# A transformer layer with attention and experts: two programs made one, with weights, norm and choice of experts moved

## The chip, the cores and the metric

The kernel runs on one core of a Trainium2 chip. The metric is device microseconds of one execution, the median of three runs. Times inside an execution come from the hardware profiler and count from the start of its span.

## What is computed

One sequence of 1024 tokens with 256 features passes through attention (16 heads of 128, rotary positions, causal mask) and then through a layer of 16 experts, two per token, with one shared expert. Both are followed by a residual sum and a layer norm without weights.

```python
x = _layernorm(x + attention(x))                  # q, k, v per head; rope; softmax; sum of o @ w_ao
logits = flat @ router_w.T
_, topk_idx = jax.lax.top_k(logits + router_bias, 2)
# combine: the softmax scores of the two chosen experts, divided by their sum
for e in range(16):
    h = silu(flat @ Wu[e]) * (flat @ Wg[e])
    out = out + combine[:, e:e + 1] * (h @ Wd[e])
out = out + silu(flat @ Su) * (flat @ Sg) @ Sd    # shared expert, hidden width 256
x = _layernorm(x + out)
```

## The kernel before

Every product is taken in three parts: each operand is split into a high part (rounded to the product format, by ScalarE or VectorE) and a low part (the rest, by a subtraction), and TensorE adds high by high, high by low and low by high. The helper `three` (lines 78 to 80) does this, so most products show those lines.

The kernel is two programs, `attention` and `experts`, each a block in which every engine has its own written order of instructions and waits on semaphores. Buffers of the first are given back before the second takes its own; a few are handed over (the residual sum `r_acc`, and `x_place`, which holds the rotary tables first and the normed rows later).

**Attention.** `attend_walk` runs each engine over 16 heads of 8 steps, one per 128 query rows, and three steps more. In step i TensorE makes the scores of tile i (line 665), turns the probabilities of tile i-2 (line 682), and in between projects q and k of the next head and the output of the head before; the products with the values come at steps 6 and 2. VectorE takes the row maximum (line 536), ScalarE the exponential (447), ScalarE copies a turned bank out as high part (438) and VectorE subtracts for the low part (549). The bank of the values product goes the same way (425 and 523) and into the output product, which VectorE adds to `r_acc` (503). GpSimd does the rotation (354, 358), after a swap of halves by a DMA of SP, and the low parts of K, Q and the weights (339). In head 15 nothing is left to project for a next head.

**Experts.** VectorE takes the norm statistics in two halves of 512 tokens (1139), ScalarE the root, VectorE five short steps (1123 to 1127) and the normed rows `x1` (1153). TensorE turns them (1341), ScalarE and VectorE split them into `x1T` (1003, 1133), TensorE makes the router logits of both halves (banks G, then turned at 1349), and VectorE chooses two experts for all 1024 tokens at once (1174 to 1189). From the ranks TensorE makes, VectorE works out a place for each token and choice (1194 to 1208). GpSimd then writes the rows to their places in memory, 8 row writes of 128 rows for each choice, 16 in all:

```python
        pool.wait_ge(place_ready, 1)
        pool.wait_ge(consts_f, 6)
        for k in range(2):
            if k == 1:
                pool.wait_ge(x1_copied, NT)
            for t in range(NT):
                nc.gpsimd.indirect_dma_start(rows_in, bass.IndirectOffsetOnAxis(ap=place[:, k, t:t + 1], axis=0),
                                             xa[k][:, t], None).then_inc(scattered, 16)
```

SP waits for all 16 and reads the rows back in tiles of 128, all of one expert. TensorE goes through 31 tiles with the weights of the expert that a packed list names, after it has waited for the shared expert's sums, for all 18 weights (`parted`) and for the list. The results are written to memory by row (982), read back, scaled, added and normed.

The weights are 18 blocks of 128x768: two halves of the shared expert and 16 experts. SP loads them into four buffers `raw` (three DMAs each), ScalarE copies the high part (`high`, line 993), VectorE subtracts for the low part (`low`, 1160). All of this lies in the second program; VectorE does `low` 0 to 2 ahead of the choice, 3 behind it, and the others among the shared expert's work, the last four at the end:

```python
        for i in range(14, NE):
            low(i)
```

The shared expert's products (`up_gate`, `down`) fill TensorE beside that.

## Time and profile before

| | |
|---|---|
| runs | 628.25, 629.55 and 626.5 us; median 628.25 |
| the profiled execution | 629.11 us, its span 627.1 us |
| granted clock, mean over the span | 0.949 |
| busy: TensorE, VectorE, ScalarE, GpSimd | 550.5, 439.0, 372.2, 344.1 us |
| last product of head 15 with the values begins | 481.5 us |
| first instructions of the second program | 490.8 us |
| first row write of the scatter | 519.1 us |
| first tile of TensorE | 548.2 us |
| last tile out | 599 us |

An engine is named in rows as PE (TensorE), PEld (its weight load), DVE (VectorE), ACT (ScalarE), POOL (GpSimd) and SP (SyncE, here only DMAs). A row of a timeline has the start, the duration, the engine, the line of the kernel, the operation with what it writes and reads, a count, and in brackets the idle time ahead of it and what ended it. DMA transfers have rows in the chain alone.

### The profile page before, as it was taken

How to read it: one execution, taken by the hardware profiler on the slowest of the kernel's cores; microseconds unless marked ns; L12 is line 12 of the kernel's file. 1: busy time of each engine (PE TensorE's matmuls, PEld its weight loads, DVE VectorE, ACT ScalarE, POOL GpSimd, SP SyncE). 2: the span in 40 equal slices, each digit the busy share in tenths (PEclk: the TensorE clock that was granted, in tenths of full speed). 3: DMA queues.
4: the chain of work that ended last, by engine and by line, in shares of the span. 5: the costliest groups of instructions: out<-in, count | busy, mean ns of one | idle time of the engine just before them, and what ended most of it. 6: DMA issues, size and time to landing. Idle time of an engine off the chain costs nothing. (4 is left out here: it accounts for less than half of the span.)

```text
span 627.1 us, 10624 instructions
## 1 busy us (share of the span) xinstructions
PE 550.5 (88%) x3403; PEld 488.2 (78%) x3403; DVE 439.0 (70%) x1056; ACT 372.2 (59%) x836; POOL 344.1 (55%) x305
## 2 busy tenths in 40 slices
PE   6699999999999999999999999999998286499920
PEld 5588888989888989888898888898887255389920
DVE  3756867786877668676867786776875777846646
ACT  3465757565756557575757575665854445457744
POOL 3785574748465846656484658575520106436652
PEclk9989999999999999999999999999998778779975
DMA  7413131422223131313232222312130327745443
GB/s 226 100 35 94 34 77 43 101 69 59 60 68 76 34 93 35 76 35 94 53 77 67 74 61 50 76 34 60 36 34 1 103 85 225 212 112 178 152 140 111
DMA packets 62212, 52.53 MB, mean 84 GB/s; under 512 B 14048, under 2 KB 51952, under 8 KB 62160
## 3 DMA queue, kind: packets, MB, share of 16 engines
q1 hardware_dynamic: 59360, 45.43, 28.1%
q0 software_dynamic: 2256, 6.17, 2.7%
q8 instruction: 29, 0.48, 0.3%
q10 hardware_dynamic: 544, 0.26, 0.1%
q14 instruction: 23, 0.19, 0.1%
HBM read 23.76 MB, written 11.30 MB: 56 GB/s over the span
## 5 line engine op out<-in xcount | busy, mean ns | idle before, releaser
L354 POOL TENSOR_TENSOR swapped<-swapped,x_place 128x512 f32<-128x512 f32 x62 | 80.4, 1296 | 127.6 <-DMA swapped<-flat 127.6
L438 ACT ACTIVATE PT_diag<-turn 128x128 fp32r<-128x128 f32 (+3 forms) x128 | 55.7, 436 | 101.2 <-PE turn L682 101.1
L549 DVE TENSOR_TENSOR PT_diag<-turn,PT_diag 128x128 fp32r<-128x128 f32 (+3 forms) x128 | 61.9, 484 | 73.3 <-ACT PT_diag L438 73.2
L447 ACT ACTIVATE probs<-probs,neg_max 128x128 f32<-128x128 f32 (+7 forms) x128 | 99.3, 776 | 16.9 <-DVE neg_max L536 15.1
L536 DVE CUSTOM_DVE_ANT_0 probs<-S,mask 128x128 f32<-128x128 f32 (+7 forms) x128 | 95.7, 748 | 9.8 <-PE S L668 9.8
L682 PE MATMUL turn<-ident_a,probs 128*128 128x128 f32 x576 | 88.5, 277 | 7.0 <-ACT probs L447 6.6
L358 POOL TENSOR_TENSOR rotated<-rotated,swapped 128x512 f32<-128x512 f32 x62 | 82.0, 1323 | 9.3 <-POOL swapped L354 0.5
L682 PEld LDWEIGHTS turn<-ident_a,probs 128*128 128x128 f32 x576 | 67.9, 142 | 16.3 <-ACT probs L447 8.8
L665 PE MATMUL S<-KT,QT 128*128 128x512 f32 (+1 forms) x192 | 67.8, 353 | 1.1 <-DVE neg_max L536 1.1
L666 PE MATMUL S<-KT,QT 128*128 128x512 f32 (+1 forms) x192 | 64.0, 346 | 0.0
L668 PE MATMUL S<-KT,QT 128*128 128x512 f32 (+1 forms) x192 | 56.1, 346 | 0.0
L339 POOL TENSOR_TENSOR KT<-rotated,KT 128x512 fp32r<-128x512 f32 x32 | 41.3, 1290 | 22.9 <-ACT KT L420 22.8
L438 ACT ACTIVATE PT_full<-turn 128x512 fp32r<-128x512 f32 x64 | 38.3, 598 | 23.6 <-PE turn L682 22.6
L549 DVE TENSOR_TENSOR PT_full<-turn,PT_full 128x512 fp32r<-128x512 f32 x64 | 43.9, 686 | 4.3 <-ACT PT_full L438 4.3
L982 POOL DMA_INDIRECT rows_out<-out_rows,targets x31 | 29.7, 959 | 31.1 <-ACT out_rows L1075 29.9
L339 POOL TENSOR_TENSOR QT<-rotated,QT 128x512 fp32r<-128x512 f32 x32 | 42.3, 1323 | 5.5 <-ACT QT L420 4.9
L665 PEld LDWEIGHTS S<-KT,QT 128*128 128x128 f32 x192 | 37.2, 194 | 5.5 <-POOL QT L339 1.4
L80 PE MATMUL O<-PT_diag,V 128*128 128x512 f32 (+3 forms) x128 | 41.4, 323 | 0.0
L79 PE MATMUL O<-PT_diag,V 128*128 128x512 f32 (+3 forms) x128 | 41.2, 322 | 0.0
L78 PE MATMUL O<-PT_diag,V 128*128 128x512 f32 (+3 forms) x128 | 40.8, 319 | 0.0
L666 PEld LDWEIGHTS S<-KT,QT 128*128 128x128 f32 x192 | 36.4, 189 | 4.2
L78 PE MATMUL C<-w_v,xT_hi 128*128 128x256 f32 x112 | 33.6, 300 | 4.6 <-POOL w_v L339 4.3
(258 smaller groups left out, 1623.3 us busy)
## 6 DMA issues: line engine op xcount, KB each, us to landing
swapped<-flat SPq DMA_DIRECT2D x128, 128.0 KB, 2.4
x_rows<-rows_in SPq DMA_DIRECT2D x31, 128.0 KB, 2.2
rows_in<-zero_row SPq DMA_DIRECT2D x15, 256.0 KB, 3.3
raw_v<-L_attn_w_av SPq DMA_DIRECT2D x16, 128.0 KB, 2.5
raw_o<-L_attn_w_ao SPq DMA_DIRECT2D x16, 128.0 KB, 2.6
raw<-L_ffn_Wu SPq DMA_DIRECT2D x16, 128.0 KB, 2.6
raw<-L_ffn_Wg SPq DMA_DIRECT2D x16, 128.0 KB, 2.9
raw<-L_ffn_Wd SPq DMA_DIRECT2D x16, 128.0 KB, 3.5
```

Source lines behind the costliest of these rows:

```text
L78: eng.matmul(out, a[0], b[0], start=start, stop=False)
L339: nc.gpsimd.tensor_tensor(lo, raw, hi.bitcast(F32), ALU.subtract).then_inc(ready, 1)
L354: nc.gpsimd.tensor_tensor(swapped[slot][:], swapped[slot][:], sin[:, half * W:(half + 1) * W], ALU.mult).then_inc(sin_done, 1)
L358: nc.gpsimd.tensor_tensor(dst[:], dst[:], swapped[slot][:], ALU.add).then_inc(rope_sum, 1)
L438: nc.scalar.activation(out, turn_ps[k % 2][:, 0:n * P].rearrange("p (a b) -> p a b", a=n), ACT.Copy).then_inc(turn_hi, 1)
L447: nc.scalar.activation(probs[:, i % 4, 0:w], probs[:, i % 4, 0:w], ACT.Exp, scale=-1.0, bias=neg_max[:, i:i + 1], accum_out=row_sum[:, i:i ...
L536: nc.vector.tensor_tensor_reduce(out=probs[:, i % 4, 0:w], in0=S_ps[i % 2][:, 0:w], in1=mask[:, T - w:T], scale=-1.0, scalar=-MASKED, op0= ...
L549: nc.vector.tensor_tensor(turned_place(1, (i - 2) % NT, part)[0], turn_ps[k % 2][:, 0:n * P].rearrange("p (a b) -> p a b", a=n), hi.bitcas ...
L665: pe.matmul(S_ps[i % 2][:, a:b], q[0], KT[0][s][:, a:b], start=True, stop=False)
L666: pe.matmul(S_ps[i % 2][:, a:b], q[0], KT[1][s][:, a:b], start=False, stop=False)
L668: ins = pe.matmul(S_ps[i % 2][:, a:b], q[1], KT[0][s][:, a:b], start=False, stop=True)
L682: ins = pe.transpose(turn_ps[k % 2][:, a * P:(a + 1) * P], probs[:, tile % 4, kt * P:(kt + 1) * P], ident[:])
```

## The change

- One program: `attention` only hands its arguments on, and `experts` contains both stages in one block. Buffers of the first stage (`early`) and of the second are given the same addresses; ScalarE's copy of a weight waits for the reader of what lay there before. The buffers `flat` and `swapped` of the rotation lie in the place of the second copy of the normed rows.
- Weights: three raw buffers in place of four. SP loads the first three at the first steps of head 14 and the others after its walk. The low part is GpSimd's work now, not VectorE's. `WEIGHTS_AT` puts weights 0 to 10 behind steps of heads 14, 15 and the three last steps, on ScalarE and GpSimd; ScalarE has the others at places in its expert order, GpSimd right after its walk and ahead of the scatter.
- Router tables are loaded in head 12 and turned at steps 3 to 5 of head 15; GpSimd's constants are made in head 15; tables of ScalarE are brought in by a Sqrt and a Silu on a spare column.
- Norm: the first half's statistics are taken while the last product with the values runs.
- Choice: each half has its own logits bank, turn and choice (`choose`). Row maximum and shifted scores move behind the list. The shared expert's products take new places in the order.

The diff, cut to its core; functions that only moved into the one program are left out:

```diff
+WEIGHTS_AT = {(H - 2, 4): 0, (H - 2, 6): 1, (H - 1, 1): 2, (H - 1, 2): 3, (H - 1, 3): 4, (H - 1, 4): 5,
+              (H - 1, 5): 6, (H - 1, 6): 7, (H - 1, 7): 8, (H, 0): 9, (H, 1): 10}
...
     cos, sin = x_place[:, 0:T], x_place[:, T:2 * T]
+    inner = xa[1][:].rearrange("p t m -> p (t m)")
+    flat = [inner[:, s * W:(s + 1) * W] for s in range(2)]
+    swapped = [inner[:, (2 + s) * W:(3 + s) * W] for s in range(2)]
...
+    raw = [sb(f"raw{s}", [P, RAW]) for s in range(3)]
...
+    with ExitStack() as early:
+        def sa(name, shape, dt=F32):
+            return early.enter_context(nc.sbuf_tensor(name, shape, dt))
...
+    weights = sb("weights", [P, NE, 2, RAW], F32R)
+    w_all = [weights[:, :, n] for n in range(2)]
...
+    rw_ps, rank_ps = C_ps[:], Y_ps[1][0]
+    flat_ps = [U_ps[1], G_ps[1]]
+    TX, UG, HT, DN = Y_ps[0], U_ps, G_ps, Y_ps[1]
...
-        sp.dma_start(rw[:], router_w).then_inc(router_in, 16)
-        sp.dma_start(bias[:], router_b.rearrange("(o e) -> o e", o=1).to_broadcast([P, E])
-                     ).then_inc(router_in, 16)
...
+        def load_weights(i):
+            e, cols = i - NS, slice(i * F, (i + 1) * F)
+            if i < NS:
+                load(su[0:1, :, cols], sg[0:1, :, cols], sd[0:1, cols, :], i)
+            else:
+                load(wu[e:e + 1], wg[e:e + 1], wd[e:e + 1], i % 3)
...
+        def step(f, p, fs, i):
+            at = f if isinstance(f, int) else 1
+            if at == H - 4 and i == 0:
+                sp.dma_start(rw[:], router_w).then_inc(router_in, 16)
+                sp.dma_start(bias[:], router_b.rearrange("(o e) -> o e", o=1).to_broadcast([P, E])
+                             ).then_inc(router_in, 16)
+            if at == H - 2 and i < 3:
+                load_weights(i)
+            if i in PROJECTED and at + 1 < H:
+                swap("qk".index(PROJECTED[i][0]), rotation_no(f, PROJECTED[i]))
...
+
+        sp.dma_start(rows_in[:, M:M + 1].rearrange("(j p) o -> p (j o)", p=P).bitcast(I32), spare[:],
+                     allow_slow_non_contiguous=True
+                     ).then_inc(rows_zeroed, 16)
+
+        for i in range(3, NE):
+            sp.wait_ge(parted, i - 2)
+            load_weights(i)
...
+        def low_weights(i):
+            low(raw[i % 3][:], w_all[0][:, i], w_all[1][:, i], weights_hi, i + 1, parted)
...
+                low_qk(f + 2, fs % 2)
+            if at == H - 1 and i == 0:
+                nc.gpsimd.memset(ones[:], 1.0).then_inc(zero_f, 1)
+                nc.gpsimd.memset(below[:], 1.0).then_inc(zero_f, 1)
+                nc.gpsimd.memset(chosen_b[:], 0.0).then_inc(zero_f, 1)
+                nc.gpsimd.memset(upto[:], 1.0).then_inc(zero_f, 1)
+                pool.wait_ge(zero_f, 4)
+                nc.gpsimd.affine_select(out=below[:], in_=below[:], compare_op=ALU.is_ge, fill=0.0, base=-1,
+                                        pattern=[[1, P]], channel_multiplier=-1).then_inc(consts_f, 1)
+                nc.gpsimd.affine_select(out=upto[:], in_=upto[:], compare_op=ALU.is_ge, fill=0.0, base=0,
+                                        pattern=[[1, E], [-1, E]], channel_multiplier=0).then_inc(consts_f, 1)
+                nc.gpsimd.iota(iota_i[:], pattern=[[1, E]], base=0, channel_multiplier=0).then_inc(consts_f, 1)
+                nc.gpsimd.iota(tile_i[:], pattern=[[1, NPACK]], base=-3, channel_multiplier=0
+                               ).then_inc(consts_f, 1)
+            if at == H - 1 and i == 2:
+                pool.wait_ge(cos_done, 4 * H)
+                for k in range(2):
+                    nc.gpsimd.iota(xa[k][:, :, M:M + 1].bitcast(I32), pattern=[[P, NT], [0, 1]], base=k * T,
+                                   channel_multiplier=1).then_inc(consts_f, 1)
+            if (at, i) in WEIGHTS_AT:
+                low_weights(WEIGHTS_AT[(at, i)])
...
+        attend_walk(pool, step)
+        for i in range(len(WEIGHTS_AT), NE):
+            low_weights(i)
         pool.wait_ge(place_ready, 1)
         pool.wait_ge(consts_f, 6)
+        pool.wait_ge(rows_zeroed, 16 * (H + 1))
         for k in range(2):
...
+        def high_weights(i):
+
+
+            if i == 0:
+                act.wait_ge(values_full, 2 * (H - 2))
+            if i == 2:
+                act.wait_ge(v_full, 2 * H)
+            if i == 3:
+                act.wait_ge(v_split, H // 2)
+                act.wait_ge(qk_split, H - 1)
...
+            if i == 15:
+                act.wait_ge(values_full, 2 * H)
+            if i == 17:
+                act.wait_ge(max_ready, NT * H)
+            act.wait_ge(w_in[i % 3], 48 * (i // 3 + 1))
+            nc.scalar.activation(w_all[0][:, i], raw[i % 3][:], ACT.Copy).then_inc(weights_hi, 1)
+
+        def high_out(f, g):
+            act.wait_ge(values_full, 2 * f + g + 1)
+            nc.scalar.activation(OT[0][:, g * W:(g + 1) * W], O_ps[:], ACT.Copy).then_inc(o_hi, 1)
...
+            if (at, i) in WEIGHTS_AT:
+                high_weights(WEIGHTS_AT[(at, i)])
+            if at == H - 1 and i == NT - 1:
+                nc.scalar.activation(warm[:, 0:1], row_sum[:, 0:1], ACT.Sqrt)
...
+        def flat_copy(w):
+            act.wait_ge(flat_full, w + 1)
+            nc.scalar.activation(flat_logits[w][:], flat_ps[w][0:E, :], ACT.Copy).then_inc(flat_copied, 1)
+
         roots(0)
-        high(0)
-        high(1)
+        high_weights(11)
+        high_out(H - 1, 1)
         turned_high(0)
         turned_high(1)
+        flat_copy(0)
         roots(1)
-        high(2)
-        high(3)
+        nc.scalar.activation(warm[:, 1:2], row_sum[:, 1:2], ACT.Silu)
+        high_weights(12)
         turned_high(2)
         turned_high(3)
-        for w in range(NW):
-            act.wait_ge(flat_full, w + 1)
-            nc.scalar.activation(flat_logits[w], flat_ps[w][0:E, :], ACT.Copy).then_inc(flat_copied, 1)
+        silu_of(0)
+        flat_copy(1)
+        hidden_of(0)
+        for i in range(13, 16):
+            high_weights(i)
+        silu_of(1)
+        for i in range(16, NE):
+            high_weights(i)
+        hidden_of(1)
         for t in range(NT):
             act.wait_ge(x1_ready, t + 1)
             nc.scalar.activation(xa[1][:, t, 0:M], xa[0][:, t, 0:M], ACT.Copy).then_inc(x1_copied, 1)
...
+            if at == H - 1 and i == GT:
+                dve.wait_ge(rw_turned, 1)
+                turned = rw_ps[:, 0:MC * E].rearrange("p (c e) -> p c e", c=MC)
+                ordered(nc.vector.tensor_copy(rwT[0][:], turned))
+                nc.vector.tensor_tensor(rwT[1][:], turned, rwT[0][:].bitcast(F32), ALU.subtract
+                                        ).then_inc(rw_ready, 1)
...
+        def statistics(h):
             for t in range(h * GT, (h + 1) * GT):
                 ins = nc.vector.bn_stats(stats[:, t], y[:, t])
             ordered(ins)
             variances(h)
...
+        def choose(h):
+
+            rows = slice(h * GT, (h + 1) * GT)
+            got = flat_ps[h][:, 0:GT * E].rearrange("p (t e) -> p t e", t=GT)
+            dve.wait_ge(logits_full, h + 1)
+            nc.vector.tensor_copy(logits[:, rows], got).then_inc(logits_taken, 1)
+            nc.vector.tensor_tensor(biased[:, rows], got, per_expert(bias[:], GT), ALU.add).then_inc(logits_taken, 1)
+            dve.wait_ge(logits_taken, 2 * h + 2)
+            for t in range(h * GT, (h + 1) * GT):
+                ins = nc.vector.max(top[:, t], biased[:, t])
+            ordered(ins)
+            for t in range(h * GT, (h + 1) * GT):
+                ins = nc.vector.max_index(top_i[:, t], top[:, t], biased[:, t])
+            ordered(ins)
+            ordered(nc.vector.tensor_copy(top_f[:, rows], top_i[:, rows]))
+            for k in range(2):
+                ins = nc.vector.tensor_tensor(chosen[:, k, rows], per_expert(iota[:], GT),
+                                              per_token(top_f[:, rows, k], GT), ALU.is_equal)
+            ordered(ins)
+            nc.vector.tensor_tensor(chosen_b[:, rows], chosen[:, 0, rows], chosen[:, 1, rows], ALU.add
+                                    ).then_inc(chosen_ready, 1)
+
...
+        statistics(0)
+        inverses(0, 0)
+        low_out(H - 1, 1)
+        normed(0)
+        dve.wait_ge(recip_ready, 2 * H)
+        add_out(2, C_ps[:], 4 * H - 1)
+        add_out(3, S_ps[0][:, W:T], 4 * H)
+        dve.wait_ge(o_added, 4 * H)
+        statistics(1)
+        turned_low(0)
+        turned_low(1)
+        inverses(1, 1)
+        normed(1)
+        dve.wait_ge(router_in, 32)
+        dve.wait_ge(consts_f, 6)
+        nc.vector.tensor_copy(tile_f[:], tile_i[:])
+        ordered(nc.vector.tensor_copy(iota[:], iota_i[:]))
+        choose(0)
         turned_low(2)
         turned_low(3)
...
+        gate(0)
+        choose(1)
+        hidden_low(0)
         dve.wait_ge(ranks_full, 1)
...
-        hidden_low(0)
         hidden_low(1)
-        for i in range(5, 10):
-            low(i)
         gate(2)
-        gate(3)
-        for i in range(10, 12):
-            low(i)
         hidden_low(2)
-        hidden_low(3)
...
         nc.vector.tensor_copy(packed[:], packed_f[:]).then_inc(owner_ready, 1)
-        for i in range(12, 14):
-            low(i)
+        gate(3)
+        hidden_low(3)
+        ordered(nc.vector.tensor_reduce(small[:, 0], logits[:], AX.X, ALU.max))
+        nc.vector.tensor_tensor(score[:], logits[:], per_token(small[:, 0], NT), ALU.subtract).then_inc(shifted, 1)
...
-        for i in range(14, NE):
-            low(i)
...
+            if at == H - 1 and i == 3:
+                chunk_read(4 * H)
+                pe.wait_ge(router_in, 32)
+                for c in range(MC):
+                    ins = pe.transpose(rw_ps[:, c * E:(c + 1) * E], rw[:, c * P:(c + 1) * P], ident[0:E, 0:E])
+                ins.then_inc(rw_turned, 1)
+            if at == H - 1 and i == 5:
+                pe.wait_ge(rw_ready, 1)
...
+        turned(0)
+        flat_logits_of(0)
+        up_gate(0)
+        logits_of(0)
+        turned(1)
         flat_logits_of(1)
...
-        up_gate(0)
+        logits_of(1)
+        pe.wait_ge(logits_taken, 4)
+        up_of(1, 0)
         pe.wait_ge(consts_f, 6)
 
-        pe.wait_ge(chosen_ready, 1)
+        pe.wait_ge(chosen_ready, 2)
```

The rest of VectorE's place list, the shared expert's arithmetic, the tiles and the end of the kernel are as before.

## Rows read from the trace of the kernel before

**Rows 1.** The timeline of TensorE from 475 to 482: start us, us, engine, line, operation.
```profile
475.95 0.95 PE L682 MATMUL turn<-ident_a,probs 128*128 128x128 f32 x7 [1.96 <-ACT probs L447]
...
477.41 0.42 PE L80 MATMUL O<-w_o,OT 128*128 128x256 f32 x1
...
481.53 0.47 PE L78 MATMUL O<-PT_full,V 128*128 128x512 f32 x1 [0.46 <-DVE PT_diag L549]
```

**Rows 2.** The timeline of ScalarE, head 15 and the table load at 512.
```profile
463.67 0.59 ACT L425 ACTIVATE OT<-O 128x512 fp32r<-128x512 f32 x1
...
475.70 0.18 ACT L447 ACTIVATION_READ_ACCUMULATOR probs<-probs,neg_max 128x1 f32 x1
476.62 0.60 ACT L438 ACTIVATE PT_full<-turn 128x512 fp32r<-128x512 f32 x1 [0.73 <-PE turn L682]
...
486.39 0.60 ACT L425 ACTIVATE OT<-O 128x512 fp32r<-128x512 f32 x1 [5.73 <-PE O L80]
...
512.14 1.28 ACT L1008 ACT_TABLE_LOAD   x1
...
513.44 0.60 ACT L1008 ACTIVATE silu<-U 128x512 f32<-128x512 f32 x1
```

**Rows 3.** The chain that ended last, in order of time: start us, us, what.
```profile
504.73 0.43 PE G L78
...
518.59 0.18 DVE place L1208
...
519.06 1.16 POOL rows_in L976
...
526.22 0.96 POOL rows_in L976
...
527.48 0.96 POOL rows_in L976
...
538.46 2.56 POOL rows_in L976
...
541.33 3.41 DMA rows_in<-xa,place
544.75 2.00 DMA x_rows<-rows_in
546.76 1.42 issue
```

**Rows 4.** The timeline of VectorE behind the last head.
```profile
490.83 1.40 DVE L1139 BATCH_NORM_STATS2 stats<-r_acc 128x6 f32<-128x256 f32 x4 [0.33 <-PEq L1455]
...
500.31 0.17 DVE L1123 RECIPROCAL small<-small 128x4 f32<-128x4 f32 x1
...
501.32 1.38 DVE L1153 TENSOR_SCALAR x_place<-r_acc,mean_var,small 128x256 f32<-128x256 f32 x4
...
510.34 0.27 DVE L1174 TENSOR_TENSOR biased<-Y,bias 128x128 f32<-128x128 f32 x1
...
515.11 0.16 DVE L1194 TENSOR_SCALAR small<-iota 128x8 f32<-128x8 f32 x1
...
543.67 3.55 DVE L1160 TENSOR_TENSOR w_all<-raw,w_all 128x768 fp32r<-128x768 f32 x4
```

**Rows 5.** Groups by line of ScalarE, 450 to 628: busy us, mean ns, idle before.
```profile
L993 ACT ACTIVATE w_all<-raw 128x768 fp32r<-128x768 f32 x18 | 14.8, 842 | 9.7 <-DMA raw<-L_ffn_Wd 6.3 <-DMA raw<-L_ffn_Sd 3.3
```

**Rows 6.** Groups by line of GpSimd over the whole span.
```profile
L339 POOL TENSOR_TENSOR w_qk<-raw_qk,w_qk 128x512 fp32r<-128x512 f32 x16 | 20.6, 1285 | 6.4 <-DVE w_qk L474 4.8 <-DVE w_qk L509 1.6
L339 POOL TENSOR_TENSOR w_o<-raw_o,w_o 128x256 fp32r<-128x256 f32 x16 | 11.9, 742 | 2.7 <-DVE w_o L517 2.7
```

**Rows 7.** The timeline of GpSimd at the change from head 14 to 15.
```profile
456.34 1.29 POOL L354 TENSOR_TENSOR swapped<-swapped,x_place 128x512 f32<-128x512 f32 x1 [6.55 <-DMA swapped<-flat]
```

**Rows 8.** DMA issues by kind: KB each, median us from issue to landing.
```profile
rows_out<-out_rows,targets POOLq DMA_INDIRECT x31, 2.4
...
raw<-L_ffn_Sd SPq DMA_DIRECT2D x2, 128.0 KB, 2.8
```

962 lines of the change are left out of this document (439 added, 523 removed).

## Prediction

> **What bounds the kernel now.** I read the page first (TensorE busy nearly throughout until slice 32 of 40, then ragged), then the chain that ended last, then the timelines of the four engines from head 14 to the first expert tile, since all that is edited lies there. Heads 0 to 13, the 31 tiles and the tail keep their instructions and order; I count them as unchanged.
>
> Three stretches follow each other between head 15 and the tiles.
> - The last head. It is a chain over TensorE, ScalarE and VectorE: TensorE stands idle 1.96 us at 475.95 and its level falls soon after (256 columns take 0.42 us at 477.41) [rows 1]. The last product with the values starts at 481.53 and is out at 486.36; the copy of its bank follows at 486.39 [rows 1, 2]. I call 486.36 V and count from it.
> - From V to the list of places: 518.59, V+32.2 [rows 3]. Norm statistics of both halves begin at 490.83 [rows 4]; the router products run at the lower level, 512 columns in 0.43 us at 504.73, which is 1.2 GHz [rows 3].
> - The scatter: 16 row writes by GpSimd from 519.06, the last issued at 541.33 and landed at 544.75; then rows are read until 546.76, and 1.42 us follow in which the chain names nobody [rows 3]. What ends them is seen on VectorE: its last four weight splits end at 547.22 [rows 4], and TensorE waits for all 18 splits and then reads the tile list before it touches a tile.
>
> **Part 1: work added to heads 14 and 15.** Eleven of 18 expert weights are now split there: ScalarE copies the high part (0.84 us, some 0.75 each where they follow one another [rows 5]), GpSimd subtracts. GpSimd's subtraction of 768 columns is in no row; 256 columns take 0.74 and 512 take 1.29 [rows 6], so 1.83 by the line through both, with 1.29 (no growth) and 1.93 (one and a half times) as ends. I take 1.85.
>
> SP's new issues: router tables ahead of a swap in head 12, three loads of three DMAs (about 0.45 us per issue) ahead of the swaps of head 14. The swaps come 1 to 2 us later; GpSimd sits idle 6.55 us before the last swap of that head [rows 7], and the K half that waits longest has some 2.5 us until its score, so I cost this at nothing (up to 1 us if that cover is gone). GpSimd's constants (1.8 us) now stand ahead of the last K subtraction of head 15, which then ends about 462.7, still ahead of its score at 464.1; nothing again, 1.85 per split if not.
>
> ScalarE is what costs. The split at step 6 of head 14 pushes a bank copy and the first copies of head 15: TensorE reaches step 2 of head 15 about 0.6 late. Split 3 stands ahead of the copy of the values bank at 463.67 [rows 2]; that copy moves to 465.1, so the output product behind it is 1.4 late. At step 5 TensorE now also waits for the turned router weights, which VectorE finishes after its step 4 work: 0.95 more, 2.3 late in all. The last exponential ends not at 475.88 [rows 2] but near 478.8, 2.9 late. Behind it stand split 8 (0.75) and the Sqrt moved forward, which brings a table load of 1.28 (the size of the one at 512.14) and itself 0.2: 2.2 us, less the 0.73 us that ScalarE idled before 476.62 [rows 2]. The copy of 476.62 comes at 480.95, 4.3 late, and the transposes, copies and subtractions behind it keep their spacing: splits 9 and 10 fall in ScalarE's idle time. So V = 490.65, 4.3 late. Ends: 1.4 (only what stands directly on that copy) and 8.2 (nine splits and the Sqrt, nothing hidden).
>
> On the table load: the rows show the load at 512.14 right behind ScalarE's copies and its first use at 513.44, 0.02 us after the load [rows 2]. The Trainium skill (ScalarE: Activation LUTs, What ACT_TABLE_LOAD costs) puts a drain of 1380 ns on top of 1283 ns; by that the sum would be 1.4 us higher. The trace has the load and no such gap, so the sum goes by 1.28.
>
> **Part 2: from V to the second half's router logits.** The first half's statistics and root are done before V. After V: bank copy, subtraction, output product as before; VectorE norms the first half (1.38) in between, so the last add ends at V+4.3 instead of V+4.15. Statistics of the second half (1.40 and two short steps [rows 4]): V+6.4. Two subtractions of 512 columns, 1.3: V+7.7. TensorE has then idled 3.6 us, so the six router products go at the lower level, 0.43 each as at 504.73 [rows 3], and 0.35 of tail: V+10.6; 1.6 us at the higher level is the other end. Now a wait appears that the old order did not have: the second root stands on ScalarE behind the copy of these logits. Copy 0.6, root 0.2, five short steps 1.0 (500.31 to 501.32), norm 1.38 [rows 4]: V+13.9, where the old order had its second norm at V+16.3. Queued behind that root are VectorE's norm, TensorE's second turn and all that follows. Constants 0.3, choice for half the rows 2.2 (the whole takes 4.0, from 510.34 to 514.3 [rows 4], less the two score steps that leave, then somewhat over half because the steps are short): V+16.4. The subtractions of the second half come after the choice: V+17.7. Its router product: 2.2 (1.6 and 2.95 as ends), V+20.0, where it was V+22.5.
>
> From there: copy, transposes, choice of the second half V+23.4, ranks 0.7, the place list 3.65 (515.11 to 518.77 [rows 3, 4]): V+28, that is 518.6, no later than now.
>
> **Part 3: the splits that are left.** The scatter does not start then. On GpSimd the splits 11 to 17 stand ahead of it in order, and ScalarE's copies 13 to 17 come only after the hidden copy, at V+21.1. Copy 0.84, three subtractions at 1.85: 13 is done at V+23.8, 14 at V+25.6, 15 at V+27.5. With three raw buffers, load 16 waits for 13: its three DMAs are issued within 0.95 and the last lands 2.8 later, as the first loads of this kind do [rows 8]: V+27.6. Copy and subtraction: V+30.3. Load 17 waits for 14, lands V+29.4; copied V+30.25, subtracted V+32.15. The scatter starts 0.3 later: 490.65 + 32.45 = 523.1, 4.0 later than 519.06. With 1.29 per subtraction it is some 1.8 less.
>
> **Part 4: the scatter and the tiles' start.** Two issues without disturbance are 1.265 apart (526.22 to 527.48); 15 such gaps are 19.0, and the rows show 22.3: 3.3 us sit in a few long issues [rows 3]. They lie beside VectorE's splits and the weight loads, and neither is left there; VectorE's gates, hidden subtractions and owner list are. I keep 0.7. Last issue 542.8 (now 541.33). Landing: 3.4 now [rows 3], 2.4 for row writes with no weights on the queues [rows 8]; I take 2.7. Rows read 2.0: 547.5 against 546.76. Then TensorE starts at once, as the 18 splits and the list are long done: 547.7 against 548.18 (546.76 and 1.42). The cover for the rest of the shared expert is the scatter itself: its sums end near 542; if it were gone, each microsecond past 547 counts in full.
>
> **Sum.** 4.3 late at V, 0.3 won from V to the scatter, 2.6 in the scatter, 0.7 in landing, 1.2 at the first tile (together 4.8 won): 0.5 won. The profiled execution took 629.11 (span 627.1 and 2.0 around it); 628.6 after. It stood 0.86 above the median of the runs, so 627.8 on that scale. A measurement of this kernel tells about 0.5%, 3.1 us, from no change: this is no change.
>
> **Rivals.**
> - Faster: the last head hides most of the copies. ScalarE idles over 3 us between 463 and 476, and the copies may fall into that. Then V is 2 late instead of 4.3, and if TensorE keeps its higher level in both router products another 1.75 go: 4.05 less, 623.7, own range 622.3 to 626. Against it: a split in order blocks a copy that is ready, and only the part before a wait hides it.
> - Slower: the clock. In the last head TensorE now waits twice for about 2 us, and one wait of 1.96 was followed by some 3.2 us at the lower level [rows 1]. Two more such stretches, in front of and in the last product with the values, cost half their length each, 1.7: 3.4 more, 631.2, own range 630 to 634. It decides once the extra lower-level time on the chain is over some 7 us. For it: the router products at 1.2 GHz after an idle time [rows 3]; against: V's own product ran at the higher level after the earlier fall.
> - The scatter's long issues stay: they would then be the writes' own. All but 0.7 of the 3.3 comes back, 2.6 more: 630.4. Against it: none of the 31 row writes of the tiles is long. The Trainium skill (SBUF — State Buffer, Who interferes with whom) says that a VectorE tensor_tensor with two SBUF inputs contends with GpSimd's reads, and infers that it leaves the writing of descriptors alone; by that VectorE's splits were not the cause, and the time is this rival's. The long issue at 538.46 [rows 3] lies beside two of VectorE's splits, which speaks the other way, but beside the last weight loads too.
>
> **How the numbers follow.** Chances: forecast 0.39 (own range 626 to 630.2), faster 0.31, clock 0.17, long issues 0.13. Below 625.1 lies 0.7 of the faster case and 0.04 of the forecast's lower edge: 0.26. Above 631.4 lies half of the clock's, and 0.07 from the upper ends of the terms of part 1 in the other two: 0.16. The rest, 0.58, is within 0.5%. The range 623.0 to 632.2 leaves out 0.1 of the faster case's tail and 0.08 of the slower ones.
>
> **What would show it.** In the changed kernel's trace: the copy of the last values bank at 490 to 491 (part 1); the second norm about 14 us behind it, the root just ahead of it waiting on ScalarE's logits copy (part 2); GpSimd's first row write released by its own split 17 and not by the place list, near 523 (part 3); 16 row writes with hardly a long one, and the first tile within 0.3 us of its rows (part 4). Wrong it would be if the first row write follows the list at once, if a wait on a weight load holds ScalarE in the last head (load 5 has the least room, under 0.5 us), or if the tile stage changes.

## The result, and the profile of the changed kernel

The changed kernel takes 630.9 us (median of 15 runs, 628.9 to 634.7), the kernel before 626.6 (15 runs beside them, 625.5 to 629.6): ratio 1.0071, 95% interval 1.0057 to 1.0085. It is 4.4 us slower, 0.7%. Forecast were 627.8 us and no change.

The profiled execution of the changed kernel has a span of 629.8 us (631.58 with what lies around it), only 2.7 over the one before. The rest is hidden in heads that the change does not touch: in the execution before, three of the heads 0 to 13 took 29.2 to 29.7 us where the others took 28.9, in the one after none. So every stretch below is counted from the first exponential of head 14 (128 columns). It starts at 428.48 before, and after at 426.64, in the timeline of ScalarE:

```profile
426.64 0.40 ACT L713 ACTIVATE probs<-probs,neg_max 128x128 f32<-128x128 f32 x1
```

| counted from there, us | before | after | forecast for the term | measured |
|---|---|---|---|---|
| copy of the last values bank (V) | 57.91 | 65.08 | +4.3 | +7.2 |
| V to the first row write | 32.67 | 35.24 | -0.3 | +2.6 |
| first row write to the last | 22.27 | 19.39 | -2.6 | -2.9 |
| last row write to the first tile's copy | 7.63 | 5.54 | -1.9 | -2.1 |
| sum: first tile's copy | 120.48 | 125.25 | -0.5 | +4.8 |

Each number is the difference of two starts in the timelines: V at 486.39 before [rows 2] and 491.72 after, the first row write at 519.06 [rows 3] and 526.96, the last at 541.33 [rows 3] and 546.35, the first tile's copy on ScalarE at 548.96 and 551.89. The 4.8 us agree with the 4.4 us of whole runs; what follows the first copy takes 77.9 us against 78.1.

The chain that ended last, after (start us, us, what):

```profile
458.64 5.80 DMA raw<-L_ffn_Wd
...
480.27 1.28 ACT L727
...
516.07 3.55 DVE chosen L1044 x2
...
546.35 2.56 DMA rows_in<-xa,place
548.93 2.13 DMA x_rows<-rows_in
551.11 0.70 PE S L1457 x2
```

Three things stand on it that did not before. A load of an expert's weights ends at 464.4, and ScalarE waits for it in the middle of the last head. The table load stands behind the last exponential. And VectorE spends long times on the choice and the place list: the same compares, `chosen`, take 0.36 us for two in choice(0) and 3.54 here.

Who waits for what in the last head shows in the timelines of ScalarE and TensorE (start us, us, engine, line, operation, in brackets the idle time before it and what ended it):

```profile
464.54 0.84 ACT L687 ACTIVATE weights<-raw 128x768 fp32r<-128x768 f32 x1 [2.08 <-DMA raw<-L_ffn_Wd]
465.29 0.58 ACT L691 ACTIVATE OT<-O 128x512 fp32r<-128x512 f32 x1
...
479.40 0.85 ACT L687 ACTIVATE weights<-raw 128x768 fp32r<-128x768 f32 x1
480.27 1.28 ACT L727 ACT_TABLE_LOAD   x1
481.57 0.20 ACT L727 ACTIVATE warm<-row_sum 128x1 f32<-128x1 f32 x1
481.68 0.58 ACT L704 ACTIVATE PT_full<-turn 128x512 fp32r<-128x512 f32 x1
...
491.72 0.60 ACT L691 ACTIVATE OT<-O 128x512 fp32r<-128x512 f32 x1 [1.35 <-PE O L79]
```

```profile
466.74 0.55 PE L77 MATMUL O<-w_o,OT 128*128 128x256 f32 x1 [2.54 <-DVE OT L904]
...
483.13 1.94 PE L1257 MATMUL turn<-ident_a,probs 128*128 128x128 f32 x8 [2.11 <-DVE PT_full L930]
```

The copy of the values bank, the counterpart of 463.67 in [rows 2], stands behind split 3, and split 3 behind its load. TensorE gets the output product 2.54 us after it had nothing else to do, and behind both idle times shown it runs at the lower level. The copy behind the last exponential starts at 481.68, which is 55.04 from the first exponential of head 14 where it was 48.14 [rows 2]: 6.9 us late.

VectorE and GpSimd behind the last head, from their timelines:

```profile
503.92 1.81 DVE L1077 CAST tile_f<-tile_i 1x40 f32<-1x40 int32 x1
...
507.60 0.36 DVE L1044 TENSOR_TENSOR chosen<-iota,top_f 128x64 f32<-128x64 f32 x2
...
515.08 0.95 DVE L1042 CAST top_f<-top_i 128x32 f32<-128x32 uint32 x1
516.07 3.54 DVE L1044 TENSOR_TENSOR chosen<-iota,top_f 128x64 f32<-128x64 f32 x2
...
520.81 1.38 DVE L1087 TENSOR_SCALAR small<-iota 128x8 f32<-128x8 f32 x1 [0.34 <-PE S L1426]
522.22 0.29 DVE L1088 TENSOR_TENSOR scratch<-S,small 128x128 f32<-128x128 f32 x1
522.54 0.29 DVE L1090 TENSOR_REDUCE tiles<-scratch 128x16 f32<-128x128 f32 x1
522.86 1.40 DVE L1091 TENSOR_TENSOR scratch<-upto,tiles 128x256 f32<-128x256 f32 x1
```

```profile
503.88 1.81 POOL L528 TENSOR_TENSOR weights<-raw,weights 128x768 fp32r<-128x768 f32 x1 [11.62 <-ACT weights L687]
514.17 5.35 POOL L528 TENSOR_TENSOR weights<-raw,weights 128x768 fp32r<-128x768 f32 x3 [8.48 <-ACT weights L687]
520.07 3.92 POOL L528 TENSOR_TENSOR weights<-raw,weights 128x768 fp32r<-128x768 f32 x2 [0.55 <-ACT weights L687]
526.96 1.16 POOL L614 DMA_INDIRECT rows_in<-x_place,place  x1 [2.97 <-DVE place L1101]
```

Each long instruction of VectorE lies beside one of GpSimd's splits: 40 elements take 1.81 us, as long as the split that began 0.04 us earlier. Two instructions beside the last two splits keep their time: a reduction, and the `tensor_tensor` with one of its sources in PSUM (`S`). GpSimd is through with its splits at 523.99 and stands idle for 2.97 us, until the place list: that list, and not split 17, releases the first row write.

### The profile page after: what moved, and what is told of

It is laid out like the page before. It is cut to its first block, busy times and chain, and to the rows that moved or that the text cites. A ratio compares the mean times of both kernels' runs of the same rounds, so it can differ in the third digit from the quotient of the medians.

```text
span 629.8 us, 10591 instructions
## 1 busy us (share of the span) xinstructions
PE 555.5 (88%) x3403; PEld 490.0 (78%) x3403; DVE 430.6 (68%) x1044; ACT 370.5 (59%) x838; POOL 374.0 (59%) x321
## 4 chain that ended last, share of the span: by engine, by line
PE 75%; ACT 6%; DVE 5%; issue 5%; POOL 4%; DMA 3%; SPq 2%; ACTq 0%; DVEq 0%; POOLq 0%
PE turn L1257 10%; PE O L79 7%; PE O L78 7%; PE O L77 6%; PE S L1241 5%; PE S L1243 5%; PE S L1240 5%; PE C L77 4%; PE C L79 4%; PE C L78 4%; PE S L77 4%; PE S L78 4%; PE S L79 4%; POOL rows_in L614 2%; PE turn L77 2%
## 5 line engine op out<-in xcount | busy, mean ns | idle before, releaser
L546 POOL TENSOR_TENSOR xa<-xa,x_place 128x512 f32<-128x512 f32 x62 | 80.3, 1295 | 127.0 <-DMA xa<-xa 127.0
L704 ACT ACTIVATE PT_diag<-turn 128x128 fp32r<-128x128 f32 (+3 forms) x128 | 55.8, 436 | 100.3 <-PE turn L1257 100.2
L713 ACT ACTIVATE probs<-probs,neg_max 128x128 f32<-128x128 f32 (+7 forms) x128 | 99.4, 777 | 12.3 <-DVE neg_max L917 10.5
L550 POOL TENSOR_TENSOR rotated<-rotated,xa 128x512 f32<-128x512 f32 x62 | 82.6, 1332 | 9.3 <-POOL xa L546 0.5
L528 POOL TENSOR_TENSOR weights<-raw,weights 128x768 fp32r<-128x768 f32 x18 | 33.0, 1840 | 32.0 <-ACT weights L687 32.0
L620 POOL DMA_INDIRECT rows_out<-out_rows,spare x31 | 29.7, 959 | 29.6 <-ACT out_rows L816 28.4
```

The source lines that it names most:

```text
L528: nc.gpsimd.tensor_tensor(lo, raw, hi.bitcast(F32), ALU.subtract).then_inc(ready, 1)
L704: nc.scalar.activation(out, turn_ps[k % 2][:, 0:n * P].rearrange("p (a b) -> p a b", a=n), ACT.Copy).then_inc(turn_hi, 1)
L713: nc.scalar.activation(probs[:, i % 4, 0:w], probs[:, i % 4, 0:w], ACT.Exp, scale=-1.0, bias=neg_max[:, i:i + 1], accum_out=row_sum[:, i:i ...
```

## The experiments

The theory has two halves. (1) The last head is late by the wait for load 3, which is issued behind a slow 15.5 KB write of row numbers in 4-byte elements (`rows_in<-spare`, 8.4 us from issue to landing), besides the copies and the table load that were counted. (2) GpSimd's splits hold up VectorE's instructions that go from SBUF to SBUF, and so make the place list late. Rivals: ScalarE's copies alone, and TensorE's lower level. All kernels below start from the changed kernel; ratios are to the kernel before, run beside them.

| kernel | V | place list | first, last row write | first tile | us | ratio, 95% interval |
|---|---|---|---|---|---|---|
| before | 57.9 | 90.1 | 90.6, 112.9 | 120.5 | 626.5 | 1 |
| changed | 65.1 | 99.9 | 100.3, 119.7 | 125.3 | 630.9 | 1.0071 (1.0057 to 1.0085) |
| row numbers later | 61.2 | 97.0 | 97.4, 116.9 | 122.3 | 628.8 | 1.0037 (1.0023 to 1.0051) |
| VectorE's lows | 66.4 | 95.0 | 95.5, 115.4 | 120.8 | 626.6 | 0.9994 (0.9977 to 1.0011) |
| copies on GpSimd | 63.8 | 99.7 | 100.2, 119.6 | 125.0 | 631.6 | 1.0073 (1.0045 to 1.0101) |
| half splits | 66.1 | 99.4 | 100.9, 120.7 | 126.3 | 633.0 | 1.0084 (1.0054 to 1.0113) |
| both edits | 61.2 | 89.8 | 90.2, 110.1 | 115.6 | 622.3 | 0.9925 (0.9903 to 0.9947) |
| table later | 60.3 | 96.5 | 96.9, 116.4 | 121.8 | 627.1 | 1.0010 (0.9993 to 1.0026) |
| quiet end | 59.3 | 86.4 | 86.9, 107.4 | 112.7 | 622.6 | 0.9930 (0.9906 to 0.9953) |
| low parts first | 60.5 | 86.4 | 86.9, 107.1 | 112.5 | 619.5 | 0.9876 (0.9852 to 0.9900) |
| order only | 61.9 | 87.7 | 88.1, 108.5 | 113.9 | 620.3 | 0.9908 (0.9890 to 0.9927) |
| early GpSimd | 60.1 | 89.2 | 89.7, 109.4 | 114.9 | 621.8 | 0.9925 (0.9907 to 0.9943) |

The stretches are from one profiled execution each, counted from the first exponential of head 14 as above.

**Row numbers later.** The write leaves its place ahead of load 3:

```diff
-        sp.dma_start(rows_in[:, M:M + 1]..., spare[:], ...).then_inc(rows_zeroed, 16)
         for i in range(3, NE):
             sp.wait_ge(parted, i - 2)
             load_weights(i)
+            if i == 14:
+                sp.dma_start(rows_in[:, M:M + 1]..., spare[:], ...).then_inc(rows_zeroed, 16)
```

> The changed kernel with one transfer moved: the 15.5 KB write of the row numbers (4-byte elements, 8.4 us from issue to landing) goes out behind load 14 in place of ahead of load 3. Theory of the last head (copies and load 3): ScalarE's wait of 2.08 us for load 3 goes, with it most of TensorE's idle 2.54 us ahead of the second output projection; the last values product ends 1.5 to 2.1 us earlier, and so does the end: about 629.0 against 630.9 of the changed kernel (ratio to before 1.004). Rival (the load is late by its own 384 KB behind the zero rows, or the wait only takes the place of another): under 0.5 us, 630.9.

Measured 628.8. ScalarE's timeline of this kernel has split 3 right behind the exponential:

```profile
462.68 0.19 ACT L713 ACTIVATION_READ_ACCUMULATOR probs<-probs,neg_max 128x1 f32 x1
462.77 0.83 ACT L687 ACTIVATE weights<-raw 128x768 fp32r<-128x768 f32 x1
463.51 0.59 ACT L691 ACTIVATE OT<-O 128x512 fp32r<-128x512 f32 x1
```

The wait is gone, and one moved transfer gives back 2.1 of the 4.4 us. In the two traces V comes 3.9 earlier, 1.8 more than the wait itself. Busy time by stretch (PE, PEld, DVE, ACT, POOL, granted clock, DMA) shows where that may come from; first the changed kernel, then this one:

```profile
465.00:470.00 5.00, 3.26 (x12) 3.00 (x13) 3.41 (x9) 4.50 (x10) 4.53 (x4) 0.67 0.52 147
480.00:485.00 5.00, 2.89 (x16) 2.63 (x15) 2.06 (x5) 3.94 (x7) 3.36 (x2) 0.53 0.60 159
```

```profile
465.00:470.00 5.00, 4.46 (x29) 3.93 (x30) 4.64 (x14) 4.42 (x10) 4.83 (x4) 1.00 0.54 158
480.00:485.00 5.00, 3.40 (x21) 3.02 (x22) 4.77 (x12) 2.70 (x5) 3.64 (x2) 1.00 0.51 133
```

Behind the wait TensorE's granted clock was 0.67 and later 0.53; without it 1.00 in both (1.00 is 2.4 GHz, 0.50 the lower level, 1.2 GHz). Eight turns that took 1.94 us at 483.13 take 1.06. Only the first of the two falls goes with the wait: in the two microseconds from 40 us behind the base the clock is 0.51 to 0.54 in the three kernels that have the wait (changed, VectorE's lows, half splits) and 1.00 in the nine others of the table. The second fall, behind the last exponential, comes and goes. VectorE's lows, which has the wait, stays at 1.00 from 50 to 54 us, and five kernels without the wait fall there (copies on GpSimd, table later, low parts first, order only, early GpSimd). Two kernels of the table, both edits and order only, are the same up to V. In that stretch they have, with the columns as above, first both edits, then order only:

```profile
476.66:480.66 4.00, 1.64 (x16) 1.47 (x15) 1.31 (x3) 3.75 (x6) 1.96 (x2) 1.00 0.43 122
```

```profile
476.24:480.24 4.00, 2.42 (x13) 2.16 (x12) 1.27 (x3) 3.78 (x6) 1.93 (x2) 0.52 0.43 118
```

From the last exponential to V order only takes 13.2 us and both edits 12.5, so this lower level costs 0.7. Another such pair (quiet end and low parts first) takes 10.6 and 11.4. Of the 3.9 us, then, some 2.2 are the wait (TensorE's output product starts 40.1 from the base, against 37.9), 0.7 the lower level right behind it (the next one starts at 43.8, against 40.9), and 1.0 lies between the last exponential and V, where the changed kernel's execution had the lower level and this one had not; that part is not shown to be the wait's. Whole runs give 2.1 us for wait and clock together, between 0.9 and 3.4 by the two intervals.

**VectorE's lows.** GpSimd stops its splits at expert 11; VectorE has 12 to 17 behind the place list, spread over its work for the shared expert. ScalarE's copies 15 to 17 move behind the list with them:

```diff
-        for i in range(len(WEIGHTS_AT), NE):
+        for i in range(len(WEIGHTS_AT), 12):
             low_weights(i)                      # GpSimd
...
         nc.vector.tensor_copy(place[:], place_f[:]).then_inc(place_ready, 1)
         gate(1)
+        low_weights(12)                         # VectorE, and 13 to 17 likewise
         hidden_low(1)
```

> The changed kernel with the low halves of experts 12 to 17 taken by VectorE after the place list (as before had them), in place of GpSimd ahead of it. Theory of the shared port (GpSimd's splits hold up VectorE's instructions in the choice and the place list): the cast of 1.81, the cast of 0.95, the two compares of 3.54 and the two of 1.38 and 1.40 us fall back to 0.17, 0.18, 0.36, 0.16 and 0.43 us; the place list comes 6 to 8 us earlier counted from the last values product; the scatter then shares its time with VectorE's lows and its issues lengthen by some 2.6 us as before had it: net 4 to 5 us, about 626.3 (ratio 0.9995). Rival (the choice is late because of TensorE's low clock or of waits on logits): the place list stays where it is, at about 35 us behind the values product, and the time within 1 us of 630.9.

Measured 626.6. VectorE's timeline of this kernel, and GpSimd's:

```profile
506.18 0.17 DVE L1085 CAST tile_f<-tile_i 1x40 f32<-1x40 int32 x1
...
515.75 0.18 DVE L1050 CAST top_f<-top_i 128x32 f32<-128x32 uint32 x1
515.97 0.36 DVE L1052 TENSOR_TENSOR chosen<-iota,top_f 128x64 f32<-128x64 f32 x2
...
518.11 0.17 DVE L1095 TENSOR_SCALAR small<-iota 128x8 f32<-128x8 f32 x1 [0.92 <-PE S L1440]
...
518.96 0.42 DVE L1099 TENSOR_TENSOR scratch<-upto,tiles 128x256 f32<-128x256 f32 x1
```

```profile
522.07 1.17 POOL L615 DMA_INDIRECT rows_in<-x_place,place  x1 [28.36 <-DVE place L1109]
```

All five fall back to their short times. The place list comes 28.6 us behind V where it was 34.8, so 6.1 us were GpSimd's doing. The time fell by 4.3 us, though V is 1.3 later in this profile, with the same instructions up to there; so much can one execution differ from another. One thing was expected wrongly: the row writes, now beside VectorE's six splits, take 19.9 us and not some 22.

**Half splits.** GpSimd's splits 13 to 17 in two instructions of 384 columns.

```diff
+            for a in range(2):
+                cols = slice(a * RAW // 2, (a + 1) * RAW // 2)
+                ins = nc.gpsimd.tensor_tensor(w_all[1][:, i, cols], raw[i % 3][:, cols],
+                                              w_all[0][:, i, cols].bitcast(F32), ALU.subtract)
```

> The changed kernel with GpSimd's low halves of experts 13 to 17 made as two instructions of 384 columns each in place of one of 768. If a blocked VectorE instruction waits until the running GpSimd instruction ends, its wait halves: of the 6 us lost in choice(1) and the place list about 3 come back, less 0.5 to 1.0 for longer splits: 628.4 (ratio 1.003). If the two engines share the port evenly at all times, or the loss has another cause, the same work blocks for the same time: 630.9 or up to 1 us more.

Measured 633.0, no different from the changed kernel. VectorE's timeline, and GpSimd's:

```profile
518.36 0.34 DVE L1050 CAST top_f<-top_i 128x32 f32<-128x32 uint32 x1
518.73 1.91 DVE L1052 TENSOR_TENSOR chosen<-iota,top_f 128x64 f32<-128x64 f32 x2
520.68 0.92 DVE L1055 TENSOR_TENSOR chosen_b<-chosen 128x64 bf16<-128x64 f32 x1
```

```profile
517.64 8.55 POOL L546 TENSOR_TENSOR weights<-raw,weights 128x384 fp32r<-128x384 f32 x8 [8.47 <-ACT weights L695]
527.12 2.01 POOL L546 TENSOR_TENSOR weights<-raw,weights 128x384 fp32r<-128x384 f32 x2 [0.94 <-ACT weights L695]
529.29 1.16 POOL L622 DMA_INDIRECT rows_in<-x_place,place  x1 [0.16 <-issue]
```

The two compares fall from 3.54 to 1.91 us, 0.8 us of delay for each where it was 1.6, as waiting for the end of the running instruction gives. But GpSimd goes on longer and meets instructions that it had not met (`chosen_b` 0.92 in place of 0.23). Choice(1) to the end of the place list takes 11.4 us against 13.1, and then the writes wait for GpSimd's own last split, which ends at 529.13. The block shortens with the instruction; the kernel gains nothing.

**Copies on GpSimd.** The high copies of experts 2 to 8 in the last head go from ScalarE to GpSimd, 0.81 to 0.84 us each, ahead of their subtraction.

```diff
+            if i in range(2, 9):
+                nc.gpsimd.tensor_copy(w_all[0][:, i], raw[i % 3][:]).then_inc(weights_gp, 1)
                 low(raw[i % 3][:], w_all[0][:, i], w_all[1][:, i], ...)
```

> The changed kernel with the seven high copies of experts 2 to 8 in the last head done by GpSimd in place of ScalarE. Theory (ScalarE's copies stretch the last head by what is left of 7.2 us after 2.1 for load 3 and 1.5 for the function table): the last values product ends 3 to 4 us earlier and the second output projection starts at once, so 5 us where the wait for load 3 also leaves ScalarE: 626 to 627.5 (ratio 0.999 to 1.001). Rival (the table load and the wait for load 3 are all of it and the copies hide): only the wait goes, 629. Second rival (GpSimd falls behind and its splits then block VectorE in the layer norm): 631 or more.

Measured 631.6: the second rival, by another way than it said. The last exponential starts 48.2 from the base, against 48.7 with the row numbers later and 51.6 in the changed kernel. The half microsecond is not the price of the copies, because VectorE loses here what ScalarE gains. ScalarE copies the values bank 0.7 us earlier than with the row numbers later (35.7 and 36.4 from the base), but VectorE subtracts for its low part 0.4 us later (37.5 and 37.05): a cast of VectorE ahead of it stands beside GpSimd's subtraction. VectorE's timeline, and GpSimd's:

```profile
462.95 1.50 DVE L910 CAST w_o<-raw_o 128x256 fp32r<-128x256 f32 x1
```

```profile
462.47 1.84 POOL L560 TENSOR_TENSOR weights<-raw,weights 128x768 fp32r<-128x768 f32 x1
```

The cast takes 0.28 us in the kernel before. In both kernels TensorE's next output product then starts at 40.9 from the base, right behind the turned router weights that VectorE makes. What the copies cost by themselves, no run here separates. Then GpSimd is late, load 9 with it, and ScalarE waits for it ahead of a copy that TensorE needs. ScalarE's timeline, and TensorE's:

```profile
481.67 0.84 ACT L699 ACTIVATE weights<-raw 128x768 fp32r<-128x768 f32 x1 [2.33 <-DMA raw<-L_ffn_Wd]
482.42 0.58 ACT L716 ACTIVATE PT_full<-turn 128x512 fp32r<-128x512 f32 x1
```

```profile
484.47 0.77 PE L78 MATMUL O<-PT_full,V 128*128 128x512 f32 x1 [1.41 <-DVE PT_diag L942]
485.04 0.63 PE L79 MATMUL O<-PT_full,V 128*128 128x512 f32 x1
...
488.99 0.40 PE L80 MATMUL O<-PT_full,V 128*128 128x512 f32 x1
```

The products behind that idle time start 0.43 us apart for 4 us, the later ones 0.23. ScalarE's wait that was removed came back some 16 us later, for another load.

**Both edits.** The first two together.

> Both single edits at once: the row numbers written behind load 14, and VectorE taking the low halves of experts 12 to 17 after the place list. If the late load and the shared port are two separate costs on one path, the gains add: 0.9994 less (1.0071 - 1.0037) = 0.9960 of before, 624.0 us. Rival (one hides the other, for instance because TensorE's clock falls wherever it waits less before): between 0.998 and 0.9994, 625.3 to 626.2.

Measured 622.3, 1.7 us better than the sum of the two. The sum is uncertain itself, by 0.0026 from its three intervals, and reaches down to 0.9934, inside this run's interval; that the two hide each other is out. The costs are separate. In the trace V is where the first edit alone had it (61.15), the place list 28.6 behind V as in the second. It is 4.2 us faster than the kernel before: mended in these two places, the change does help.

**Table later, quiet end, low parts first, order only.** Four kernels tell what else stood on the path.

```diff
-            if at == H - 1 and i == NT - 1:
-                nc.scalar.activation(warm[:, 0:1], row_sum[:, 0:1], ACT.Sqrt)
...
+        nc.scalar.activation(warm[:, 0:1], row_sum[:, 0:1], ACT.Sqrt)
         roots(0)
```

> The kernel with the row numbers written later, and beside it the early square root (which loads ScalarE's function table, 1.28 us, with 0.20 us of its own) moved from the last exponential to just ahead of the first root, where ScalarE was idle for 3.0 us. If the table load stands on the path, as the prediction's part 1 had it, the copy behind the last exponential and with it the end come 1.4 us earlier than without this move: 1.0015 of before, 627.4 us. Rival (TensorE turns the last tiles no earlier, or the low clock takes it): no change, 1.0037 of before, 628.8.

Measured 627.1, beside 628.8 without this move: 1.7 us, near the expected 1.4, for a load of 1.28 and a root of 0.20; by the two intervals it may be 0.3 to 3.1. In the traces V comes 0.8 earlier, but this execution had the lower level behind the last exponential and the other had not, which cost 0.7 in the pair above.

```diff
-              (H - 1, 5): 6, (H - 1, 6): 7, (H - 1, 7): 8, (H, 0): 9, (H, 1): 10}
+              (H - 1, 5): 6, (H - 1, 6): 7, (H, 0): 8, (H, 1): 9}
```

> Both single edits, the table load ahead of the first root, and the high copies of experts 8 to 10 one step later, so that none of them stands between the last exponential and the turned weights of the last tiles. Theory: 1.4 us for the table and 0.8 for the copy of expert 8 come off the last head: 0.9960 less 0.0035, 0.9925 of before, 621.9 us. Rival (the head is held by VectorE and TensorE by then): 0.996.

Measured 622.6, no better than both edits alone (622.3), though in its trace the first tile comes 2.9 us earlier; 1.9 of that lies between the last exponential and V (12.5 and 10.6), with both executions at the higher level. That execution had lost 2.5 us in heads 1 and 5 (30.0 and 30.4 us where the others take 28.9), which no edit touches.

```diff
-        choose(0)
         turned_low(2)
         turned_low(3)
+        choose(0)
```

> The kernel before this one with VectorE's two low parts of the second half's turned rows ahead of choice(0) in place of behind it. Theory: choice(0) took 2.3 us ahead of TensorE's second router product and now fits into VectorE's idle 3.1 to 3.5 us beside that product: place list and end 2 to 2.3 us earlier, 0.989 of before, 619.7 us. Rival (the second logits then wait for the first choice, or TensorE's low clock takes the gain): within 0.5 us of the run before this one.

Measured 619.5, the fastest: 1.2% under the kernel before, 1.8% under the changed one. From the copy of the first half's router logits to that of the second it takes 7.5 us, where the kernel ahead of it took 9.9: choice(0) now runs while TensorE makes the second product. Not all of the 2.4 us is its doing, as the first copy came 1.1 later behind V in this execution. V to the place list is 1.2 shorter (25.9 against 27.1), V itself 1.2 later, so the first tile stands where it stood (112.5 and 112.7). The two traces therefore don't show where the 3.1 us of the whole runs come from; the long heads 1 and 5 of the kernel ahead are not excluded.

> Both single edits and VectorE's new order (low parts of the second half's turned rows ahead of choice(0)), with the table load and the copies of experts 8 to 10 left where the change put them. The trace said that moving those two saves 2.9 us between the start of head 14 and the first tile, the times of whole runs said nothing (0.9925 and 0.9930). If the 2.9 us are real, this kernel stands 1.5 to 2.9 us over the one with all edits (0.9876): 0.990 to 0.992, 620.5 to 621.7 us. If the last head hides them, it equals it: 0.9876, 619.5.

Measured 620.3 (0.9908): over the kernel with all edits it is 2.0 us by the ratios, whose intervals just overlap, 0.8 by the medians and 1.4 by the traces. From the last exponential to V it takes 13.2 us against 11.4, both at the lower level: 1.8 for the load, the root and a copy. So table and copies are on the path; why the pair before it didn't show it in whole runs stays open. Against both edits alone this kernel tells what the order is worth: 2.0 us by the medians (622.3 and 620.3), with intervals that overlap, and a first tile 1.7 earlier in the traces. Whether the long heads 1 and 5 belong to that program or to that execution was not tried.

**Early GpSimd.** The kernel with all edits, but splits 12 to 14 on GpSimd right behind V, beside VectorE's norm of the first half.

```diff
         high_out(H - 1, 1)
+        for i in range(12, 15):
+            high_weights(i)
         turned_high(0)
```

> The kernel with all edits, and in it the high copies of experts 12 to 14 right behind ScalarE's last copy of the values bank and their low halves on GpSimd right after, some 489 to 495 us, beside VectorE's norm of the first half (four instructions from SBUF to SBUF, 1.38 us); VectorE has only 15 to 17 left. If GpSimd's splits hold up such VectorE instructions wherever they meet, the norm and the place list behind it come 1.5 to 4 us later and the end with them, 0.990 to 0.994. Rival (only instructions with two SBUF sources and casts are held up, the norm has one source): the norm stays at 1.38 us, and three splits less beside the scatter make it equal or up to 0.5 us faster, 0.987 to 0.988.

Measured 621.8, 2.3 us slower, and the norm tells why. VectorE's and GpSimd's timelines of this kernel, then VectorE's of the one without:

```profile
488.17 4.83 DVE L1032 TENSOR_SCALAR x_place<-r_acc,mean_var,small 128x256 f32<-128x256 f32 x4
```

```profile
487.05 5.47 POOL L529 TENSOR_TENSOR weights<-raw,weights 128x768 fp32r<-128x768 f32 x3 [1.07 <-ACT weights L688]
```

```profile
488.90 1.81 DVE L1033 TENSOR_SCALAR x_place<-r_acc,mean_var,small 128x256 f32<-128x256 f32 x4
```

Four norms that take 1.38 us in the changed kernel take 4.83 beside three splits. The theory named the place ahead of the run, and the block is there: it is not a matter of the choice, nor only of instructions with two sources.

## Why the prediction was wrong, step by step

The forecast's mechanisms were mostly there; two steps failed, each by close to 3 us, and both to the same side.

**Part 1, the last head: the term was 4.3 and measured 7.2.** The step that failed is a wait that the sum put at nothing. It has "Split 3 stands ahead of the copy of the values bank at 463.67" and takes the load of that split to be there; the changed kernel waits 2.08 us for it. Of "SP's new issues ... I cost this at nothing" the forecast looked at the swaps behind the loads, and not at what the loads stand behind: the write of the row numbers, 8.4 us to landing, whose delay had cost nothing as nothing waited for it. Its sign of error was named (a wait on a weight load), its place was not: load 5 was said to have the least room, load 3 had none. Without the wait, in row numbers later, the other steps come out a little under the forecast: the copy of the values bank 1.2 late (forecast 1.4), the last exponential 2.5 (2.9), and the copy behind it 4.0 (4.3; 479.19 less 427.08, against 48.14). V itself is then 3.2 late at the higher level, and 4.0 late in order only, whose execution had the lower level behind the last exponential, as the kernel before has [rows 1]. The table load was on the path for its own length, 1.28, and no gap lies on either side of it: the copy ahead of it ends at 480.25, 480.27 and 1.28 is 481.55, and the root starts at 481.57. The Trainium skill (ScalarE: Activation LUTs, What ACT_TABLE_LOAD costs) adds a drain of 1380 ns; the trace shows none here, and the measurement decides.

**Part 2, V to the place list: the step that failed is the list at V+28.** Measured V+34.8. The wait of VectorE for the root was as told (2.37 us idle), the norm ended at V+12.3 (forecast 13.9, since the first router product ran at the higher level, 0.23 us per 512 columns), and the second product's copy came at V+20.5 (20.0). Then choice(1) and the list took 13.1 us against 7.6 without GpSimd's splits. With the splits away from it, the list is at V+28.6. The instructions were counted rightly, at the durations of a trace in which GpSimd did nothing beside them.

The Trainium skill (SBUF — State Buffer, Who interferes with whom) states that VectorE and GpSimd share one pair of SBUF ports, that whoever comes first holds it for its whole instruction while the other stands still, and that casts and tensor_scalar in the two-port modes and a tensor_tensor with two SBUF inputs are what meets it on VectorE's side. The traces agree: 1.81 for 40 elements, 3.54 to 1.91 with half the length, 4.83 for the norm. The forecast drew on that page for the row writes and not for the splits that it moved onto GpSimd beside VectorE.

**Part 3, the splits that are left: right in time, wrong in what it releases.** Split 17 was done at V+32.3 (forecast 32.15), and GpSimd's 768 columns take 1.83 us (1.85). It was not the last thing: the list came 2.7 us later.

**Part 4, the row writes and the tiles' start: right.** 19.4 us from the first to the last write (19.7), landing 2.56 (2.7), rows 2.13 (2.0), and TensorE starts 0.05 us behind them. The rival that the long issues belong to the writes is out. Which of VectorE's splits and the weight loads had made them long is not settled: with six of VectorE's splits beside them the writes take 19.8 to 20.5 us, 0.4 to 1.1 more.

**The rivals.** The slower one forecast 631.2, close to the time, by TensorE's lower level, and it came so close by luck: the level cost some 0.7 us behind the wait for load 3, as its consequence, and the fall behind the last exponential, 0.7 to 1.0, is one that the kernel before has too [rows 1]. The rival had 3.4. The faster one had the copies hidden. With the wait gone the last exponential is still 2.5 us late, so not all of the added work is; how much of that is the copies stays open.

## What to carry to other kernels

Work that is moved onto an idle engine is priced with the durations of a trace in which that engine stood idle; before using them, list what the neighbour will do in the same microseconds, and which of its instructions keep to SBUF. A transfer that delays nobody today delays the first load that is put behind it: look at what the queue holds ahead of a new load, not only at what is behind it. And when a large change comes out near nothing, mend it before it is dropped: here two moves of a few lines turned 0.7% slower into 0.7% faster, and three more into 1.2%.

## What the runs showed of the hardware

- A cast of 40 elements on one partition took 1.81 us beside a GpSimd subtraction of 1.81, and 0.17 alone; one of 128x256 took 1.50 beside such a subtraction, and 0.28 in the kernel before. Beside the same splits a reduction (0.29), the index search (0.17) and instructions with a source in PSUM (0.29) kept their times.
- The length of the block follows the length of GpSimd's instruction: for two compares 0.36 us alone, 1.91 beside halves of 384 columns, 3.54 beside 768.
- GpSimd's copy of 128x768 with rounding took 0.81 to 0.84 us, as long as ScalarE's, while its subtraction of the same size takes 1.83.
- Kernels that are the same up to V had the lower level behind the last exponential in one execution (0.52 over 4 us) and not in another (1.00), and it cost 0.7 to 0.8 us.
